# Megabyte loads cut into pieces and set between the transposes, and half of the input statistics taken in place

**Trace summary.** The page is one execution under the profiler, slowest core; times in us unless marked ns, Lnnn a source line. Parts: engine busy times, 40 slices in busy tenths (PEclk is TensorE's granted clock), DMA queues, the critical chain, the costliest instruction groups (busy, mean ns, idle before and its releaser), DMA issues.

```text
span 2994.0 us, 61652 instructions
## 1 busy us (share of the span) xinstructions
PE 2664.2 (89%) x25344; PEld 1679.4 (56%) x25344; DVE 1465.0 (49%) x2960; ACT 1822.2 (61%) x2576; POOL 1869.8 (62%) x1300
## 2 busy tenths in 40 slices
PE   8478699997999999998999989998999989999698
PEld 6345454665556655565546655566556655466346
DVE  4255464445634555355644456355643556345413
ACT  1286677556764667556775567655785567756331
POOL 0276778556775668656784668746785567755331
PEclk7588899999999999999999999999999999999899
DMA  5189897678876887778877688767977788668513
GB/s 188 60 152 197 149 183 152 135 138 181 152 151 140 164 160 151 152 143 164 166 144 152 141 169 149 152 141 153 177 154 141 140 176 153 134 119 149 111 29 71
DMA packets 1332376, 436.50 MB, mean 146 GB/s; under 512 B 1252608, under 2 KB 1301888, under 8 KB 1328640
## 3 DMA queue, kind: packets, MB, share of 16 engines
q1 hardware_dynamic: 1332096, 432.56, 72.7%
HBM read 107.40 MB, written 23.07 MB: 44 GB/s over the span
## 4 chain that ended last, share of the span: by engine, by line
PE 64%; DVE 11%; ACT 7%; issue 6%; POOL 6%; DMA 4%; POOLq 0%; ACTq 0%; DVEq 0%; SPq 0%
PE work L732 34%; PE work L806 11%; PE scores L732 10%; PE scores L759 7%; DVE small L982 4%; POOL probs_hl L1160 3%; DMA probs_t<-probs_hl 3%; ACT probs L911 3%; PE work L781 3%; DVE x_z L1081 2%; ACT z_staging L959 1%; ACT staging L943 1%; ACT probs_hl L921 1%; POOL att_u L1165 1%; DVE z L1081 1%
## 5 line engine op out<-in xcount | busy, mean ns | idle before, releaser
L1160 POOL TENSOR_TENSOR probs_hl<-probs,probs_hl 128x1024 f16<-128x1024 f32 x576 | 1230.5, 2144 | 148.2 <-ACT probs_hl L921 146.1
L911 ACT ACTIVATE probs<-scores,small 128x1024 f32<-128x1024 f32 x576 | 688.5, 1195 | 692.2 <-DVE small L987 689.6
L982 DVE TENSOR_REDUCE small<-scores 128x1 f32<-128x1024 f32 x576 | 701.2, 1217 | 669.9 <-PE scores L759 342.6
L921 ACT ACTIVATE probs_hl<-probs 128x1024 f16<-128x1024 f32 x576 | 603.4, 1048 | 36.5 <-DMA probs_t<-probs_hl 30.2
L759 PE MATMUL scores<-nat 64*128 64x512 f16 x3072 | 387.0, 386 | 99.2 <-ACT probs L911 96.4
L1171 POOL TENSOR_TENSOR att_u<-pv_staging,att_u 128x256 f16<-128x256 f32 (+1 forms) x171 | 99.2, 591 | 576.1 <-DVE pv_staging L1013 576.1
L732 PE MATMUL work<-probs_t,att_u 128*128 128x128 f16 x6144 | 373.2, 225 | 58.1 <-ACT staging L943 35.0
L806 PE MATMUL work<-probs_t,nat 128*64 128x256 f16 x6144 | 379.7, 283 | 47.7 <-DMA probs_t<-probs_hl 47.5
L732 PEld LDWEIGHTS work<-probs_t,att_u 128*128 128x128 f16 x6144 | 366.3, 101 | 62.7 <-ACT staging L943 38.2
L806 PEld LDWEIGHTS work<-probs_t,nat 128*64 128x64 f16 x6144 | 356.5, 115 | 52.9 <-issue 51.0
L732 PE MATMUL work<-z,wqkv_pair 128*128 128x512 f16 x1536 | 355.0, 383 | 20.2 <-issue 9.9
(11 more groups left out here) (111 smaller groups left out, 2454.5 us busy)
## 6 DMA issues: line engine op xcount, KB each, us to landing
wide<-w_wide SPq DMA_DIRECT2D x24, 1024.0 KB, 5.9
xin_g<-x SPq DMA_DIRECT2D x16, 1024.0 KB, 6.6
wqkv_pair<-w_pairs SPq DMA_DIRECT2D x32, 512.0 KB, 4.9
x_z<-x SPq DMA_DIRECT2D x16, 1024.0 KB, 6.3
y<-x_z SPq DMA_DIRECT2D x32, 512.0 KB, 3.7
z_staging<-x SPq DMA_DIRECT2D x56, 256.0 KB, 3.7
probs_t<-probs_hl SPq DMA_TRANSPOSE x576, 4.5
wqkv_pair<-w_pairs SPq DMA_DIRECT2D x32, 256.0 KB, 3.9
```

The lines of the kernel that those rows point to most:

```text
L911: nc.scalar.activation(probs32[k % P32_SLOTS], scores[:, k % BANKS0, :, :].rearrange("p a t -> p (a t)"), ACT.Exp, bias=exp_bias[:, k % BA ...
L921: nc.scalar.activation(probs_hi[k % BOTH_SLOTS], probs32[k % P32_SLOTS], ACT.Copy).then_inc(hi_done, 1)
L982: v.tensor_reduce(neg_max[:, k % BANKS0:k % BANKS0 + 1], scores[:, k % BANKS0, :, :], AX.XY, ALU.max, negate=True).then_inc(neg_max_done, 1)
L1160: g.tensor_tensor(probs_lo[k % BOTH_SLOTS], probs32[k % P32_SLOTS], probs_hi[k % BOTH_SLOTS], ALU.subtract).then_inc(lo_done, 1)
```

**Old kernel.**

| what | before |
|---|---|
| time, median of three | 2995.44 us |
| profiled execution: its own time / its span | 2995.82 us / 2994.0 us |
| busy: TensorE / VectorE / ScalarE / GpSimd | 2664.2 (89%) / 1465.0 (49%) / 1822.2 (61%) / 1869.8 us (62%) |
| share of the DMA engines that the packets of the main queue took | 72.7% |
| moved by DMA in all | 436.50 MB |
| share of DMA in the chain that ended last | 4% |
| a load of 1024 KB, issue to landing (wide / xin_g / x1) | 5.9 / 6.6 / 6.3 us |
| a load of 256 KB into z_staging (56 of them), issue to landing | 3.7 us |
| a transpose, issue to landing, median / longest | 4.5 / 9.5 us |
| TensorE waits for transposes (line 806), all | 47.5 us in 15 waits |
| SyncE queue waits for statistics (line 681), all | 53.4 us in 13 waits |
| chain: TensorE starts the two first u products after the wu load | 1203.52 us |
| chain: ScalarE normalises the second half of the next image | 1383.11 us |
| chain: VectorE, first row maximum after the evacuation in slot 48 | 1328.11 us |

**Reference program.**

```python
def _L0_conv_ref(x, norm_w, norm_b, qkv_w, qkv_b, proj_w, proj_b):
    xn = group_norm(x, norm_w, norm_b)
    qkv = jnp.einsum('oc,bchw->bohw', qkv_w, xn).reshape(B, 3 * C, T) + qkv_b[None, :, None]
    ...
    w = jnp.einsum('bct,bcs->bts', q * scale, k * scale)
    w = jax.nn.softmax(w.astype(jnp.float32), axis=-1).astype(qkv.dtype)
    a = jnp.einsum('bts,bcs->bct', w, v)
    ...
    return x + h

def _L1_conv_ref(x, gn_gamma, gn_beta, q_w, q_b, k_w, k_b, v_w, v_b, proj_w, proj_b):
    hn = group_norm(x, gn_gamma, gn_beta)
    ...
    scores = jnp.einsum('bci,bcj->bij', q, k) * scale
    attn = jax.nn.softmax(scores, axis=-1)
    out = jnp.einsum('bcj,bij->bci', v, attn).reshape(b, c, h, w)
    out = conv1x1(out, proj_w, proj_b)
    return x + out
```

**Change tried.** The loads of `wide`, `xin_g` and `x1`, one of 1024 KB each before, become two or four pieces at successive slots (wu: two of 512 KB; x second half: two pieces of 512 KB worth of chunks, issued as four loads of 256 KB). The waits of the first piece stand for all, and consumers count all pieces. Statistics of the first half of the next image are taken from `xin_g` in slots 45 to 48, not from chunks; only the four chunks of the second half are still loaded for the statistics. The means and sums of the norm move from slots 39, 41 and 43 to 48, 50 and 52.

```diff
--- before.py
+++ after.py
@@ -77,15 +77,19 @@
 GN1_MEANS, GN1_SUMS, GN1_SCALES = 10, (12, 14), 14
 Z1_AT = {15: (0, 1), 16: (2, 3), 17: (4, 5), 18: (6, 7)}
-STAT_LOADS = {22 + 2 * j: j for j in range(8)}
-GN0_STATS = {25 + 2 * j: j for j in range(8)}
-GN0_MEANS, GN0_SUMS, GN0_SCALES = 39, (41, 43), 43
-X_LOADS = {42: 0, 58: 1}
+STAT_LOADS = {22: 0, 24: 1, 26: 2, 28: 3}
+GN0_STATS = {25: (1, 0), 27: (1, 1), 29: (1, 2), 31: (1, 3), 45: (0, 0), 46: (0, 1), 47: (0, 2), 48: (0, 3)}
+GN0_MEANS, GN0_SUMS, GN0_SCALES = 48, (50, 52), 52
+X_LOADS = {40: (0, (0,)), 41: (0, (1,)), 42: (0, (2,)), 43: (0, (3,)), 58: (1, (0, 1)), 59: (1, (2, 3))}
 Z0_AT = {54: (0,), 55: (1,), 56: (2,), 57: (3,), 60: (4, 5), 61: (6, 7)}
-Y_LOADS = {56: 0, 66: 1}
-WM_LOAD, WU_LOAD, WP_LOAD = 12, 24, 36
+Y_LOADS = {54: (0, 0), 55: (0, 1), 56: (0, 2), 57: (0, 3), 66: (1, 0), 67: (1, 1), 68: (1, 2), 69: (1, 3)}
+WM_LOADS = {12: (0,), 13: (1,), 14: (2,), 15: (3,)}
+WU_LOADS = {24: (0, 1), 25: (2, 3)}
+WP_LOADS = {36: (0,), 37: (1,), 38: (2,), 39: (3,)}
+WIDE_PARTS = 4
 Y_STORE_LAG = PV1_LAG + 2
 
 PERIODS = range(-1, B + 1)
@@ -375,8 +379,9 @@
                 load_weights(wp0t, "p0_t", loaded_wp0)
 
                 for h in range(2):
-                    sp.dma_start(xin_v[:, h], x[0].rearrange("(c p) t -> p c t", p=P)[:, :, h * HALF:h * HALF + HALF])\
-                      .then_inc(x_loaded[h], 16)
+                    for c in range(CT):
+                        sp.dma_start(xin_v[:, h, c], x[0].rearrange("(c p) t -> p c t", p=P)[:, c, h * HALF:h * HALF + HALF])\
+                          .then_inc(x_loaded[h], 16)
 
                 sp.wait_ge(w0_split, CT)
                 for s in range(2):
@@ -672,14 +677,17 @@
                     cols = slice((u - 1) * P, (u + 1) * P)
                     sp.dma_start(of_batch(y, b)[:, :, cols], x1[:, :, cols]).then_inc(y_stored[u // CT], DMA_INC)
 
-                def load_chunk(b, j):
-
-                    if j < 2:
+                def load_wide(which, i, done):
+                    cols = slice(i * 2 * C, (i + 1) * 2 * C)
+                    sp.dma_start(wide[:, cols], scratch_wide[which][:, cols]).then_inc(done, DMA_INC)
+
+                def load_chunk(b, c):
+
+                    if c < 2:
                         sp.wait_ge(z_lo, z_rows(0, b, 0))
                     else:
-                        sp.wait_ge(gn_chain, NORM_NO[(0, b)] * (2 * CT + GN_CHAIN) + j - 1)
-                    sp.dma_start(zst[:, j % 2, :], of_batch(x, b)[:, j % CT, cols_of(j // CT)])\
-                      .then_inc(chunk_loaded[j % 2], DMA_INC)
+                        sp.wait_ge(gn_chain, NORM_NO[(0, b)] * (2 * CT + GN_CHAIN) + c - 1)
+                    sp.dma_start(zst[:, c % 2, :], of_batch(x, b)[:, c, cols_of(1)]).then_inc(chunk_loaded[c % 2], DMA_INC)
 
                 load_w_qk(0)
                 load_w_v(0)
@@ -691,30 +699,36 @@
                     for piece in PIECES_AT.get(earlier(b, s, 2), ()):
                         if piece[0] == "qkv":
                             weights_after(piece)
-                    if s == WU_LOAD and has_l1(b):
-                        sp.wait_ge(piece_done, PIECE_NO[("g", b - 1, 1, CT - 1)] + 1)
-                        sp.dma_start(wide[:, :], scratch_wide[1]).then_inc(wu_loaded, DMA_INC)
-                    if s == WM_LOAD and has_l1(b):
-                        sp.wait_ge(piece_done, PIECE_NO[("proj", b - 1, 1, CT - 1)] + 1)
-                        sp.dma_start(wide[:, :], scratch_wide[0]).then_inc(wm_loaded, DMA_INC)
-                    if s == WP_LOAD and has_l0(b):
+                    for i in WM_LOADS.get(s, ()):
                         if has_l1(b):
-                            sp.wait_ge(piece_done, PIECE_NO[("u", b - 1, TT - 1)] + 1)
-                        sp.dma_start(wide[:, :], scratch_wide[2]).then_inc(wp_loaded, DMA_INC)
+                            if i == 0:
+                                sp.wait_ge(piece_done, PIECE_NO[("proj", b - 1, 1, CT - 1)] + 1)
+                            load_wide(0, i, wm_loaded)
+                    for i in WU_LOADS.get(s, ()):
+                        if has_l1(b):
+                            if i == 0:
+                                sp.wait_ge(piece_done, PIECE_NO[("g", b - 1, 1, CT - 1)] + 1)
+                            load_wide(1, i, wu_loaded)
+                    for i in WP_LOADS.get(s, ()):
+                        if has_l0(b):
+                            if i == 0 and has_l1(b):
+                                sp.wait_ge(piece_done, PIECE_NO[("u", b - 1, TT - 1)] + 1)
+                            load_wide(2, i, wp_loaded)
                     if s in STAT_LOADS and b >= 0 and has_next(b):
                         load_chunk(b + 1, STAT_LOADS[s])
                     if s in X_LOADS and b >= 0 and has_next(b):
-                        h = X_LOADS[s]
-                        sp.wait_ge(z32_done, z_rows(0, b, CT * h + CT))
-                        if has_l1(b):
-                            sp.wait_ge(scores_done, unit_no(1, b - 1, CT * h + CT - 1) + 1)
-                        sp.dma_start(xin_v[:, h], of_batch(x, b + 1)[:, :, cols_of(h)]).then_inc(x_loaded[h], DMA_INC)
+                        h, chunks = X_LOADS[s]
+                        for c in chunks:
+                            if c == 0:
+                                sp.wait_ge(z32_done, z_rows(0, b, CT * h + CT))
+                                if has_l1(b):
+                                    sp.wait_ge(scores_done, unit_no(1, b - 1, CT * h + CT - 1) + 1)
+                            sp.dma_start(xin_v[:, h, c], of_batch(x, b + 1)[:, c, cols_of(h)]).then_inc(x_loaded[h], DMA_INC)
                     if s in Y_LOADS and has_l0(b):
-                        h = Y_LOADS[s]
-                        if has_l1(b):
+                        h, c = Y_LOADS[s]
+                        if c == 0 and has_l1(b):
                             sp.wait_ge(y_stored[h], b * 2 * DMA_INC)
-                        sp.dma_start(x1[:, :, cols_of(h)], of_batch(x, b)[:, :, cols_of(h)])\
-                          .then_inc(resid_loaded[h], DMA_INC)
+                        sp.dma_start(x1[:, c, cols_of(h)], of_batch(x, b)[:, c, cols_of(h)]).then_inc(resid_loaded[h], DMA_INC)
                     stored = earlier(b, s, Y_STORE_LAG)
                     if stored in UNIT_NO and unit_at(*stored)[0] == 1 and unit_at(*stored)[1] % 2 == 1:
                         store_y(stored[0] - 1, unit_at(*stored)[1])
@@ -855,7 +869,7 @@
                     if o == 0:
                         pe.wait_ge(att_lo, PV0_NO[("pv0", b, PAIRS * QUARTERS - QUARTERS + 2 * half + 1)] + 1)
                         if half == 0:
-                            pe.wait_ge(wp_loaded, (b + 1) * DMA_INC)
+                            pe.wait_ge(wp_loaded, (b + 1) * WIDE_PARTS * DMA_INC)
                     bank_free(piece)
                     products(bank(piece), [(lambda s, i=i: wide_v[:, s, i, o * P:o * P + P],
                                             lambda s, i=i: att[:, s, i, cols_of(half)]) for i in range(PAIRS)])\
@@ -864,7 +878,7 @@
                 def g_piece(piece):
                     _, b, half, o = piece
                     if half == 0 and o == 0:
-                        pe.wait_ge(wm_loaded, (b + 1) * DMA_INC)
+                        pe.wait_ge(wm_loaded, (b + 1) * WIDE_PARTS * DMA_INC)
                     if o == 0:
                         pe.wait_ge(z_lo, z_rows(1, b, CT * half + CT))
                     bank_free(piece)
@@ -875,7 +889,7 @@
                 def u_piece(piece):
                     _, b, m = piece
                     if m == 0:
-                        pe.wait_ge(wu_loaded, (b + 1) * DMA_INC)
+                        pe.wait_ge(wu_loaded, (b + 1) * WIDE_PARTS * DMA_INC)
                     bank_free(piece)
                     products(bank(piece), [(lambda s, c=c: z1[:, s, c, m * P:m * P + P],
                                             lambda s, c=c: wide_v[:, s, c, :]) for c in range(CT)])\
@@ -953,7 +967,7 @@
                         if i == 0:
                             act.wait_ge(z_coef, 2 * NORM_NO[(layer, b)] + 2)
                         if layer == 0 and c == 0:
-                            act.wait_ge(x_loaded[half], (b + 1) * DMA_INC)
+                            act.wait_ge(x_loaded[half], (b + 1) * CT * DMA_INC)
                         if n >= 2:
                             act.wait_ge(z_lo, n - 1)
                         nc.scalar.activation(zst[:, n % 2, :], src, ACT.Identity, scale=gn[:, 8, c:c + 1],
@@ -1056,7 +1070,7 @@
                 def residual0(piece):
                     _, b, half, o = piece
                     src = stg_of(piece)
-                    dve.wait_ge(resid_loaded[half], (b + 1) * DMA_INC)
+                    dve.wait_ge(resid_loaded[half], (b + 1) * CT * DMA_INC)
                     v.tensor_tensor(x1[:, o, cols_of(half)], src, x1[:, o, cols_of(half)], ALU.add).then_inc(resid_done, 1)
```

(15 more changed lines are left out.)

**Predicted.** TensorE was taken to set the pace in the steady periods, the first full period excepted. A gain of 20 us against costs of 12 us over seven periods made 8 us less: 2987 us, between 2964 and 3008 us.

**After the run.** New time over old: 1.0096, so slower.

The changed kernel took 3023.42 us (median of four executions, 3021.05 to 3032.4) against 2994.78 us for the kernel before beside it. The ratio is 1.0096, with a 95% interval of 1.0059 to 1.0133: it is slower, by about 1%. Run again on another chip it took 3022.27 us against 2997.32, a ratio of 1.0081 (1.0065 to 1.0097).

The account below looks back on a forecast made before the run.

Parts of the forecast that it names:

- the gain of 20 us: TensorE's waits: 10 us less for transposes in the first full period, 6 us elsewhere, some 4 us from the queue's waits.
- the 7 us for the late pieces: Second halves of wu and x land later: 1 us a period on both together, over seven periods.
- What bounds the kernel: TensorE sets the pace in steady periods, busy 334.60 of 360 us, hardly waiting for transposes; first full period excepted.
- The late half of wu: Second half of wu issued near 1199.5 instead of 1193.33, landing about 1204, products starting 1203.52; with x, 1 us a period.
- The late half of x: Last piece issued about 1379 instead of 1373.82, landing near 1383, ScalarE wanting it at 1383.11; with wu, 1 us a period.
- The gain for the transposes: A third of TensorE's waits for transposes goes: 10 of 29.6 us in the first full period, 6 of the other 18.
- The gain from the queue's waits for statistics: Most of the queue's 53.4 us of waits for statistics goes, worth some 4 us more.
- The statistics in slot 48: VectorE gets a statistics step and the means just ahead of a row maximum on the chain: 0.7 us a period.
- The other side: Late pieces cost TensorE about 2.5 us more in each of seven periods, transposes gain nothing: about 3020 us; chance 0.18.

**Why the prediction was wrong.**

Forecast was a small gain, 2987 us with 2964 to 3008 as its range; measured was 3023 us and a ratio of 1.0096. The main cause is the second half of the weights wu, which is now issued one slot later, behind a transpose, and comes too late for the product that waits for it in every period: TensorE's waits for the wide weights grew from 4.8 to 15.0 us, and with all four pieces of wu issued together at slot 24, and nothing else altered, the ratio fell to 1.0022. Executions of one kernel scatter with TensorE's mean granted clock, by 2.6 us for 0.001, so times are also compared carried to one clock, 0.954. At that equal clock the change costs some 20 us, and 14 to 16 of them are gone with that edit. Two steps of the prediction failed: the gain of 20 us, which did not come, and the 7 us for the late pieces, which were about 20.

- **What bounds the kernel: right.** TensorE sets the pace in the steady periods; it was busy 332.86 of 360 us after as 334.60 before. With wu alone cut and spread, 8.4 us more of waiting made the kernel 8 us slower.
- **The late half of wu: right in kind, too small in size.** The prediction had the second half issued 6.2 us after the first and landing 4.5 us later, half a microsecond past the product's start, and put 1 us a period, 7 us in all, on this and on the late half of x together. In the period that it looked at, the pieces went out 6.8 us behind the first ones and took 5.2 us from issue to the product's start, so the product started 12.0 us after the first issue where it started 10.1 us after it before. The prediction's own row could have warned of this: there the next transpose starts 3.6 us after the load was issued, and two of them take 8.38 us, so that a piece behind one of them would go out near 1201 us and not near 1199.5 (an estimate, half of the 8.38 us). The waits were 0.45 to 2.37 us in the seven steady periods, 9.7 us in all. Within the whole change the late half is worth 14 to 16 us at equal clock; 9.6 us of that are waits, and what the rest is isn't settled. Cut and spread alone in the kernel before, wu cost 8 us. The waits themselves are longer with the statistics in place (16.3 and 15.0 us) than without (13.6 us).
- **The late half of x: right in kind.** ScalarE waits 4.6 us in all for x to normalise it, one wait of 3.2 us in the first full period, behind which TensorE stands 9.61 us instead of 6.3. With the second halves of x and y issued at once as well, the time at equal clock fell by another 4.6 us, to that of the kernel before. x and y were not taken apart, so how the 4.6 us divide is open.
- **The gain for the transposes: wrong, the step that was missed by most and that turned the sign.** The prediction took a third off TensorE's waits for transposes, 16 us, for shorter bursts and fewer loads. They went from 47.5 to 50.0 us; in the first full period (160 to 500 us) from 29.6 to 26.6, with 3.1 us more for the exponentials beside it. With the statistics alone they were 26.0 us there, and 30.0 us with all the loads cut and the statistics as before; so even the 3 us come with the chunk loads that fell away and not with the cut. Nor did they shorten the kernel: the statistics alone took 2999.3 us at equal clock, as before.
- **The gain from the queue's waits for statistics: wrong.** 53.4 us of such waits vanished, and the queue waited 45.8 us longer for GpSimd's low parts (1065.1 to 1110.9). What it no longer waited for the statistics it waited for the most part for GpSimd; 4 us were credited and nothing came. The statistics alone, with 7 MB less to move, gave a ratio of 1.0012 (0.9992 to 1.0032).
- **The statistics in slot 48: right in place, too dear.** VectorE takes them and the means (0.68 and 0.17 us) just ahead of a row maximum, as was said. The prediction put 0.7 us a period, 5 us in all, on them; with the statistics alone the kernel took 2999.3 us at equal clock, against 2999.6 before, so no such cost is seen.
- **The other side: right in direction.** The strongest rival was named as late pieces that cost 2.5 us more a period, with no gain for the transposes, and 3020 us. Both halves of it came. Its time is near the measured one in part by luck: it had the late pieces at 3.5 us a period, they cost about 2.8 at equal clock, and some 5 us of the measured time go with the clock, which it left out. Its weight was too small: 0.18. The range ended at 3008 us, below what was measured.

The clock was left out of the sum. It goes with some 5 us: the changed kernel had a mean granted clock of 0.9524 over eight executions, against 0.9542. One stretch at the lower clock stood behind a wait for wu itself, the longest of 2.37 us, after which 24 products took 7.02 us instead of 5.35. The rest isn't shown to be the change's doing: the kernel with every load cut and every piece at its old slot had a mean of 0.9524 too, and lost nothing at equal clock.

**What to carry to other kernels.**

A load cut into pieces is there when its last piece is, so the last piece must be issued at least its own landing time ahead of the consumer. Measure both in the trace: here the whole load was issued 10.1 us ahead of its product, and the last pieces 3.3 us ahead of the moment when TensorE was ready, where 5.2 us were needed. In a queue that is issued in order, a slot later means behind the next transfer and behind the wait for that transfer's data. Before crediting a gain for shorter bursts or fewer queue waits, see whether the engine that sets the pace waits for them: here removing 53 us of queue waits and 7 MB of transfers was worth nothing measurable.

**What was not expected of the hardware.**

Most of the scatter of one kernel's executions goes with TensorE's clock. The kernel before ranged from 2988.89 to 3015.36 us with mean granted clocks of 0.959 and 0.949, 2.6 us for 0.001; so a difference of 10 us between two kernels is seen better at equal clock than in the raw medians. For the kernel before, the spread of the 32 executions about their mean (one standard deviation) is 7.0 us raw and 2.0 us at equal clock. In the trace, a pause of 2.98 us ahead of a group of twelve products left them at full clock before (2.76 us), and a pause of 2.99 us in the same place was followed by a granted clock of 0.54 after (4.20 us); in the 3.50 us that end 0.4 us ahead of the pause's end TensorE had been busy for 0.90 and 0.89 us. The Trainium skill ("TensorE: Matmul & The Clock Gate", Part 1) says that the hardware judges activity in windows that run free of the kernel. The two pauses agree with that, since TensorE's busy time ahead of them is the same to 0.01 us; no run here tests it.

Four transfers of 256 KB issued back to back did as well as one of 1 MB: the four issues took the queue 2.49 us where the one took 1.15, and the kernel with every load so cut took 3001.85 us against 3000.91 with the loads whole (2999.8 and 2999.3 at equal clock).
